# Graph layer on one core: edge products scaled by node on ScalarE and summed over types on VectorE, with the counts' reciprocals kept on chip

## The chip, the cores and the metric

One core of one Trainium2 chip runs the kernel. The metric is the device time of one execution in microseconds. Engines: TensorE (PE; its weight loads are PEld), VectorE (DVE), ScalarE (ACT), GpSimd (POOL) and SyncE (SP).

## The reference

A graph of 3125 nodes with 128 features, 50000 edges sorted by destination, 16 edge types and 8 node types:

```python
h = jnp.maximum(_layernorm(x, axis=-1), 0.0)
hW = einsum('nd,tdf->tnf', h, W_edge) + b_edge[:, None, :]
msg = hW[etypes, src]
counts = segment_sum(ones, dst * T + etypes)         # edges per node and type
agg = segment_sum(msg / counts[seg][:, None], dst)
hN = einsum('nd,tdf->tnf', h, W_node) + b_node[:, None, :]
x = x + relu(hN[ntypes, arange(N)] + agg)
```

So a node gets, for each edge type, the mean of the transformed features of its neighbours over edges of this type, then the sum over the 16 types.

## The kernel before

The weights are applied after the sum: for a destination n and a type t the kernel first sums h of the sources, S[feature, t, n], and then multiplies by W_edge[t]. Nodes are tiled in 25 blocks of 128 (NB; the last has 53), edges in 391 tiles of 128, two of them a pair (196 pairs).

**Preparation.** x is loaded and normalised; h, times 4096, is written to DRAM as a table of two float16 halves (h_table). Columns of source, destination and type are turned by TensorE. A flag tells whether the edges fit the fast path (they do in the drawn inputs; the slow path, the Else branches, doesn't run). Counts by type and node are made by small matmuls of one-hots into two SBUF tables of 16 rows, cnt_q[0] and cnt_q[1]. DVE adds them (line 990), takes their minimum with 1 for the biases (line 993, into bsel). SP writes the sum to DRAM (422) and loads it back as 128 rows of 400 (426); DVE makes the reciprocals (996, 998), and SP writes them to rc_table (428).

**Gathers.** POOL issues one indirect DMA for each tile of 128 edges: 128 rows of h_table into a slot of G (line 390). Before each, POOL waits until the third one before it has landed (NEAR = 3). G has slots for 35 pairs. The second tile of each eighth pair isn't gathered: DVE builds one-hots of its sources (`dve_fetch`, line 267), TensorE multiplies them by h (`pe_fetch`, line 276, in misc), and ACT copies the result to G (`act_fetch`, line 283).

**A pair.** DVE builds two one-hot matrices over (type, node in a window of 14 or 24) (`onehot`, line 964), TensorE multiplies the gathered rows by them (`sums`, line 693) into one of four banks acc, and DVE adds the window to S (`add`, line 973). S is a ring of four blocks.

**A block** is eight pairs (u or v counts them). At the end of block b, DVE multiplies the block's 16 x 128 columns of S by the reciprocals rcb, which SP has broadcast to 128 partitions (`sp_load_rc`, 1 MB, two buffers), into Sn (`dve_scale`, line 353). ACT then zeroes the columns of S (`act_zero`, line 309). In block b + 1, TensorE puts node and bias products into out_ps at v = 0 (`pe_out_node`, lines 328 and 330), adds the 16 edge products in the same accumulation at v = 2 and 3 (`pe_out_edge`, line 337), and DVE finishes at v = 5: maximum with 0, plus x (`dve_finish`, line 360); SP stores. For the node part ACT makes eight masked identities (`act_node`, line 296), TensorE multiplies h by them (`pe_node`, line 317, at v = 6), and ACT copies the result to hN (`act_node_out`, lines 303 and 304). An f32 matmul shows as two instructions.

Each engine runs its list in the order written, with semaphores between engines. ACT's order in a block is node_out(b), zero(b - 1), node(b + 1), fetch(b). Before the eighth pair TensorE waits for `fetched`.

Of the kernel before, what the change touches and what calls it, by code (L numbers as in the profile page):

```python
# [25 lines left out]
def gnn_layer(nc, x, src, dst, etype, ntype, w_edge, b_edge, w_node, b_node, out):  # L26
# [39 lines left out]
    RCW = NB * R * P // P  # L66

    h_table = nc.dram_tensor("h_table", (NB * P, 2 * D), F16, kind="Internal").ap()
    cnt_table = nc.dram_tensor("cnt_table", (NB, R, P), F32, kind="Internal").ap()
    rc_table = nc.dram_tensor("rc_table", (NB, R, P), F32, kind="Internal").ap()  # L70

    ctx = ExitStack()
    with ctx:
# [12 lines left out]
        union_a = sb("union_a", [P, 2 * R * P], F32)  # L86
        hf = union_a[:, 0:NB * D].rearrange("p (b d) -> p b d", d=D)
        Sn = union_a[:, :].rearrange("p (q t n) -> p q t n", q=2, t=R)
# [5 lines left out]
        cnt = cnt_q[0]  # L94
        rc_w = union_a[:, CN:CN + RCW]
        rcb = union_b[:, :].rearrange("p (q t n) -> p q t n", q=2, t=R)
# [60 lines left out]
        grc = sb("grc", [R, P], F32)  # L157
# [10 lines left out]
        out_ps = ps("out_ps", [P, P])  # L168
# [18 lines left out]
        cnt_moved = sem("cnt_moved")  # L187
# [20 lines left out]
        rc_stored = sem("rc_stored")  # L208
# [6 lines left out]
        rc_in = [sem("rc_in0"), sem("rc_in1")]  # L215
        scaled = sem("scaled")
        zeroed = sem("zeroed")
# [3 lines left out]
        out_mm = sem("out_mm")  # L221
# [17 lines left out]
        g_rcst = sem("g_rcst")  # L239
# [60 lines left out]
        def act_node_out(act, b, p):  # L300
            act.wait_ge(node_mm, b + 3)
            act.wait_ge(out_mm, b + 1)
# [19 lines left out]
        def pe_out_node(pe, b, p, into=None, rows=P):  # L322
            into = out_ps if into is None else into
            pe.wait_ge(hn_ready, b + 2)
            if into is out_ps:
                pe.wait_ge(fin, b + 2)
            for k in range(K):
                nc.tensor.matmul(into[0:rows, 0:D], hN[:, p, k, 0:rows], w_all[:, R + k, :],  # L328
                                 start=(k == 0), stop=False)
            nc.tensor.matmul(into[0:rows, 0:D], bs[0:40, p, 0:rows], bias[0:40, :], start=False, stop=False)  # L330

        def pe_out_edge(pe, b, p, half, into=None, rows=P):
            into = out_ps if into is None else into
            if half == 0:
                pe.wait_ge(scaled, b + 3)
            for t in range(half * R // 2, (half + 1) * R // 2):
                last = nc.tensor.matmul(into[0:rows, 0:D], Sn[:, p, t, 0:rows], w_all[:, t, :],  # L337
                                        start=False, stop=(t == R - 1))
            if half == 1:
                last.then_inc(out_mm, 1)  # L340

        def pe_out(pe, b, p):
            pe_out_node(pe, b, p)
            pe_out_edge(pe, b, p, 0)
            pe_out_edge(pe, b, p, 1)

        def dve_scale(dve, b, p, r, use, rows=P):
            dve.wait_ge(rc_in[p], (use + 1) * 16)
            dve.wait_ge(out_mm, b + 1)
            if rows == P:  # L350

                dve.wait_ge(zeroed, b + 1)
# [3 lines left out]
        def dve_finish(dve, b, p, result=None, rows=P):  # L356
            result = out_ps if result is None else result
            dve.wait_ge(out_mm, b + 3)
            dve.wait_ge(os_free, b + 1)
            nc.vector.scalar_tensor_tensor(os_[0:rows, p, :], result[0:rows, 0:D], 0.0,  # L360
# [37 lines left out]
        def _(sp):  # L398
# [18 lines left out]
            with sp.If(bad < 1):  # L417
# [3 lines left out]
                sp.wait_ge(cnt_ready, 1)  # L421
                sp.dma_start(cnt_table.rearrange("b t n -> t b n"),
                             cnt[:, 0:NB * P].rearrange("t (b n) -> t b n", n=P)).then_inc(cnt_moved, 16)
                sp.wait_ge(cnt_moved, 16)
                wide = "b t n -> (b t n)"
                sp.dma_start(rc_w, cnt_table.rearrange(wide).rearrange("(p c) -> p c", p=P)).then_inc(cnt_moved, 16)
                sp.wait_ge(rc_ready, 1)
                sp.dma_start(rc_table.rearrange(wide).rearrange("(p c) -> p c", p=P), rc_w).then_inc(rc_stored, 16)
                sp.wait_ge(rc_stored, 16)

                def body(i, first):
                    for g in range(4):
                        if not (first and g < 2):
                            sp_load_row(sp, 4 * i + g, g % 2)
                        sp_load_rc(sp, 4 * i + g, g % 2)
# [5 lines left out]
                sp_load_rc(sp, NB - 1, 0)  # L441
                for b in (NB - 3, NB - 2, NB - 1):
                    sp_store(sp, b, b % 2, b // 2, NLAST if b == NB - 1 else P)
            with sp.Else():
                def one(b, p, use, rows=P):
                    sp.wait_ge(g_rc, b + 1)
                    sp.dma_start(rc_table[bass.ds(b, 1)].rearrange("o t n -> (o t) n"),
                                 grc[:, :]).then_inc(g_rcst, 16)
                    sp.wait_ge(g_rcst, (b + 1) * 16)
                    sp_load_rc(sp, b, p)  # L450
# [68 lines left out]
        def _(act):  # L519
# [51 lines left out]
            for s in (zeroed, hn_ready, fetched):  # L571
                act.sem_inc(s, 1)
            act.wait_ge(consts, 6)
# [9 lines left out]
            with act.If(bad < 1):  # L583
# [15 lines left out]
                act.wait_ge(ind_ready, 1)  # L599

                def body(i, first):
# [10 lines left out]
                act_node_out(act, NB - 1, 0)  # L612
            with act.Else():
# [9 lines left out]
                def one(b, p):  # L623
# [3 lines left out]
                    act_node_out(act, b, p)  # L627
                    act_zero(act, b, p)
# [7 lines left out]
        def _(pe):  # L636
# [16 lines left out]
            for s in (node_mm, out_mm):  # L653
                pe.sem_inc(s, 2)
# [6 lines left out]
            with pe.If(bad < 1):  # L661
# [41 lines left out]
                pe_node(pe, 0, 0)  # L703

                def body(i, first):
                    for u in range(BODY):
# [27 lines left out]
                for b, p, into, rows in ((NB - 2, 1, out_ps, P), (NB - 1, 0, misc, NLAST)):  # L734
                    for half in range(2):
                        pe_out_edge(pe, b, p, half, into, rows)
            with pe.Else():
# [14 lines left out]
                def one(s, b, p):  # L752
                    pe.wait_ge(g_blk, b + 1)
                    tile(s, b * NT, True, False)
# [4 lines left out]
                    pe_out(pe, b, p)  # L759
# [8 lines left out]
        def _(dve):  # L768
# [142 lines left out]
            for s in (scaled, fin, os_free, row_used):  # L911
# [6 lines left out]
            def rc_of(rc, ind, count, steps_before, done):  # L918

                nc.vector.tensor_scalar(ind, count, 1.0, None, ALU.min).then_inc(cvec, 1)  # L920
                nc.vector.tensor_scalar(rc, count, 1.0, H_SCALE, ALU.max, ALU.mult).then_inc(cvec, 1)
                dve.wait_ge(cvec, steps_before + 2)
                nc.vector.reciprocal(rc, rc).then_inc(done, 1)

            with dve.If(bad < 1):
# [67 lines left out]
                nc.vector.tensor_scalar(bsel[0:R, :], cnt[:, 0:NB * P], 1.0, None, ALU.min).then_inc(ind_ready, 1)  # L993
                dve.wait_ge(count_set, 2)
                dve.wait_ge(cnt_moved, 32)
                nc.vector.tensor_scalar(rc_w, rc_w, 1.0, H_SCALE, ALU.max, ALU.mult).then_inc(cvec, 1)
                dve.wait_ge(cvec, 1)
                nc.vector.reciprocal(rc_w, rc_w).then_inc(rc_ready, 1)
# [37 lines left out]
                dve.wait_ge(s_add, LATE + ITERS * PER + 1)  # L1036
                dve_scale(dve, NB - 1, 0, 0, (NB - 1) // 2, NLAST)
# [77 lines left out]
```

## Time and profile before

| | us |
|---|---|
| median of 3 runs | 618.42 (615.21 to 619.84) |
| the profiled execution | 619.73 |
| its span, first to last instruction | 617.9 |
| busy: PE, DVE, ACT, POOL | 430.9, 363.0, 172.6, 409.7 |
| DMA: bytes moved, mean rate | 60.35 MB, 98 GB/s |
| mean granted TensorE clock | 0.905 |

The span has a preparation of some 70 us, a loop over 24 blocks, and the last block's end. A share of busy time is a mean over these stretches. The idle time of an engine costs only where the engine sets the end.

### The profile page before, as it was taken

Reading aid. Unit: us, or ns where it says so; the run is one execution under the profiler, and the core shown is the slowest. Engines: PE = TensorE matmul, PEld = TensorE weight load, DVE = VectorE, ACT = ScalarE, POOL = GpSimd, SP = SyncE. Lnnn points to the kernel's source line nnn. Section 1 sums busy time; section 2 is a strip of 40 time slices with the busy share of each in tenths; the row PEclk is TensorE's granted clock in tenths of the full one; section 3 lists DMA queues with packets and bytes.
Section 4 is the critical chain, followed back from the end, with each engine's and each line's share of the span. In section 5 each row is a group of like instructions: output and inputs, shape, how many; then the busy total and the mean of one; then the engine's idle time right before and its main releaser. Section 6 shows DMA issues by size and latency. Waiting matters only on the chain.

```text
span 617.9 us, 9756 instructions
## 1 busy us (share of the span) xinstructions
PE 430.9 (70%) x3143; PEld 349.6 (57%) x3143; DVE 363.0 (59%) x913; ACT 172.6 (28%) x402; POOL 409.7 (66%) x384
## 2 busy tenths in 40 slices
PE   0259849987688587686586576686676686686687
PEld 0259638866477366475465455464555475565467
DVE  6966778876645546545546545545646546546633
ACT  2922424433312303303303303303203303303300
POOL 8067875666776576766766775766766766777760
PEclk9999969997977977988988997978988977988989
DMA  5541154333323313313313313323323313313310
GB/s 150 151 106 53 45 187 144 119 113 112 126 55 105 116 51 111 123 53 108 118 54 112 123 52 108 101 66 111 96 76 116 119 56 108 120 54 109 114 55 13
DMA packets 32497, 60.35 MB, mean 98 GB/s; under 512 B 7416, under 2 KB 22836, under 8 KB 29236
## 3 DMA queue, kind: packets, MB, share of 16 engines
q1 hardware_dynamic: 19372, 34.83, 16.8%
q0 software_dynamic: 11776, 24.14, 13.5%
q10 hardware_dynamic: 1296, 0.71, 0.5%
q8 instruction: 28, 0.46, 0.3%
q14 instruction: 25, 0.20, 0.1%
HBM read 56.01 MB, written 3.65 MB: 97 GB/s over the span
## 4 chain that ended last, share of the span: by engine, by line
DMA 57%; issue 16%; PE 15%; POOL 7%; DVE 2%; ACT 1%; SPq 1%; POOLq 0%; DVEq 0%; ACTq 0%
DMA G<-h_table,src_t 56%; POOL G L390 7%; PE out_ps L337 6%; PE acc L693 5%; PE misc L276 2%; DMA xs<-in_x_dram 1%; PE out_ps L328 1%; ACT union_a L543 1%; PE misc L337 1%; SPq L402 1%; POOLq L505 0%; DVE bsel L907 0%; PE misc L328 0%; PE node_ps L317 0%; PE out_ps L330 0%
## 5 line engine op out<-in xcount | busy, mean ns | idle before, releaser
L390 POOL DMA_INDIRECT G<-h_table,src_t x368 | 396.2, 1077 | 190.8 <-DMA G<-h_table,src_t 114.6
L693 PE MATMUL acc<-oh,G 128*128 128x384 f16 (+1 forms) x784 | 146.8, 319 | 150.8 <-issue 97.4
L973 DVE TENSOR_TENSOR S<-S,acc 128x384 f32 x196 | 108.4, 553 | 205.3 <-PE acc L693 204.9
L693 PEld LDWEIGHTS acc<-oh,G 128*128 128x128 f16 x784 | 74.2, 104 | 214.0 <-issue 137.7
L337 PE MATMUL out_ps<-w_all,union_a 128*128 128x128 f32 x768 | 117.6, 319 | 0.0
L337 PEld LDWEIGHTS out_ps<-w_all,union_a 128*128 128x128 f32 x768 | 113.8, 235 | 0.7
L964 DVE TENSOR_SCALAR oh<-iota,seg 128x224 f16<-128x224 f16 (+1 forms) x396 | 102.6, 312 | 9.8 <-issue 9.8
L283 ACT ACTIVATE G<-misc 128x256 f16<-128x256 f32 x24 | 9.2, 383 | 314.3 <-PE misc L276 299.9
L276 PE MATMUL misc<-hh,union_c 128*128 128x256 f16 x600 | 78.3, 275 | 0.0
L276 PEld LDWEIGHTS misc<-hh,union_c 128*128 128x128 f16 x600 | 59.1, 99 | 5.6
L296 ACT ACTIVATE dg<-id,wmask 128x128 f16<-128x128 f16 x200 | 60.7, 386 | 0.0
L309 ACT ACTIVATE S<-zcol 128x2048 f32<-128x2048 f32 x23 | 43.9, 1909 | 59.2 <-DVE union_a L353 59.2
L353 DVE TENSOR_TENSOR union_a<-S,union_b 128x2048 f32<-128x2048 f32 (+1 forms) x25 | 56.1, 2245 | 0.9
L267 DVE TENSOR_TENSOR union_c<-src_r,union_d 128x1024 f16<-128x1024 f16 (+1 forms) x72 | 51.0, 709 | 2.5
L328 PE MATMUL out_ps<-w_all,hN 128*128 128x128 f32 x384 | 51.1, 290 | 0.0
L328 PEld LDWEIGHTS out_ps<-w_all,hN 128*128 128x128 f32 x384 | 48.7, 206 | 0.0
L673 PE MATMUL acc<-union_c 128*16 128x44 f16 x392 | 31.0, 256 | 6.9 <-DVE union_c L931 6.9
L673 PEld LDWEIGHTS acc<-union_c 128*16 128x16 f16 x392 | 30.8, 114 | 7.0 <-DVE union_c L931 7.0
L317 PE MATMUL node_ps<-dg,hh 128*128 128x512 f16 x100 | 26.5, 389 | 0.0
L304 ACT ACTIVATE hN<-node_ps 128x1024 f32<-128x1024 f32 x25 | 25.0, 1000 | 0.0
L641 PE MATMUL acc<-id,union_b 128*128 128x128 f32 x12 | 2.8, 423 | 17.1 <-DVE union_b L837 17.1
L317 PEld LDWEIGHTS node_ps<-dg,hh 128*128 128x128 f16 x100 | 10.0, 100 | 6.8 <-issue 0.6
(97 smaller groups left out, 172.2 us busy)
## 6 DMA issues: line engine op xcount, KB each, us to landing
union_b<-rc_table SPq DMA_DIRECT2D x25, 1024.0 KB, 4.8
G<-h_table,src_t POOLq DMA_INDIRECT x368, 2.5
h_table<-hh SPq DMA_DIRECT2D x5, 320.0 KB, 2.6
src_row<-in_src_dram SPq DMA_DIRECT2D x24, 64.0 KB, 3.0
out_dram<-os SPq DMA_DIRECT2D x24, 64.0 KB
xs<-in_x_dram SPq DMA_DIRECT2D x4, 320.0 KB, 5.4
w_all<-in_L_gnn_W_node_dram SPq DMA_DIRECT2D x1, 512.0 KB
xs<-in_x_dram SPq DMA_DIRECT2D x1, 256.0 KB
```

The costliest lines, as they stand in the source:

```text
L267: nc.vector.tensor_tensor(fetch[:, first:end, :], src_r16[:, p:p + 1, :].to_broadcast([P, end - first, P]), node_of[:, first:end, :], ALU. ...
L276: last = nc.tensor.matmul(misc[:, 0:2 * D], fetch[:, k, :], hh[:, k, :], start=(k == 0), stop=(k == NB - 1))
L296: last = nc.scalar.activation(dg[:, p, k, :], id16[:, :], ACT.Copy, scale=wmask[:, bass.ds(b, 1), k])
L309: nc.scalar.activation(S[:, :, r * P:(r + 1) * P], zeros3, ACT.Copy).then_inc(zeroed, 1)
L328: nc.tensor.matmul(into[0:rows, 0:D], hN[:, p, k, 0:rows], w_all[:, R + k, :], start=(k == 0), stop=False)
L337: last = nc.tensor.matmul(into[0:rows, 0:D], Sn[:, p, t, 0:rows], w_all[:, t, :], start=False, stop=(t == R - 1))
L353: nc.vector.tensor_tensor(Sn[:, p, :, 0:rows], S[:, :, r * P:r * P + rows], rcb[:, p, :, 0:rows], ALU.mult).then_inc(scaled, 1)
L390: nc.gpsimd.indirect_dma_start(out=G[:, slot, :], out_offset=None, in_=h_table[:, :], in_offset=bass.IndirectOffsetOnAxis(ap=index, axis=0 ...
L673: last = nc.tensor.matmul(bank[0:R, v * WQ:(v + 1) * WQ], tcnt[:, q, :, 4 * v + a], ncnt[:, q, :, 4 * v + a], start=(a == 0), stop=(a == 3))
L693: last = nc.tensor.matmul(window[:, :, 0:w], G[:, 2 * g_slot + a, part * D:(part + 1) * D], oh[:, o, a, 0:R * w].rearrange("p (t n) -> p t ...
L964: last = nc.vector.tensor_scalar(oh[:, o, a, 0:width], iota_w[:, 0:width], cols[:, a:a + 1], None, ALU.is_equal)
L973: nc.vector.tensor_tensor(span, span, acc[bank][:, 0:R * W].rearrange("p (t n) -> p t n", n=W), ALU.add).then_inc(s_add, 1)
```

## The change

Scaling by a count's reciprocal is moved behind the product with the weights. The output of an edge product has nodes on its partitions, so the reciprocal is a scale per partition, rc[:, b * 16 + t]. TensorE multiplies S itself, without the copy Sn, and each type's product stays apart: four parts of four types (TQ), in turn in the banks misc and out_ps, after the node part (PARTS_O = 5). ACT copies each product with its scale to Y (17 rows of 128: 16 types and the node part), and DVE sums the 17 rows and finishes in the next pair. The counts are turned on TensorE into the layout of rc and DVE makes the reciprocals from there; the tables in DRAM and the broadcasts go. ACT's order becomes node_out(b), node(b + 1), scale(b - 1), zero(b - 1), fetch(b).

```diff
-        def sp_load_rc(sp, b, p):
-            sp.wait_ge(scaled, b + 1)
-            sp.dma_start(rcb[:, p, :, :].rearrange("p t n -> p (t n)"),
-                         rc_table[bass.ds(b, 1)].rearrange("o t n -> o (t n)").to_broadcast([P, R * P])
-                         ).then_inc(rc_in[p], 16)
@@ pe_fetch, part 0
                 pe.wait_ge(fetched, b + 1)
+                pe.wait_ge(scaled, PARTS_O * b + 1)
@@
+        def act_scale(act, b, p, rows=P):
+            for k in range(PARTS_O):
+                act.wait_ge(part_mm, PARTS_O * (b + 2) + k + 1)
+                if k == 0:
+                    act.wait_ge(summed, b + 1)
+                for j in range(TQ if k else 1):
+                    t = (k - 1) * TQ + j if k else R
+                    last = nc.scalar.activation(Y[0:rows, p, t, :], part_ps[k % 2][0:rows, j * D:(j + 1) * D], ACT.Copy,
+                                                scale=rc[0:rows, bass.ds(b * R + t, 1)] if k else 1.0)
+                last.then_inc(scaled, 1)
+
         def act_zero(act, b, r):
-            act.wait_ge(scaled, b + 3)
+            act.wait_ge(part_mm, PARTS_O * (b + 3))
@@
+        def pe_part_free(pe, b, k):
+            pe.wait_ge(scaled, PARTS_O * b + (2, 1, 3, 4, 5)[k])
...
+        def pe_edges(pe, b, r, k, adds, rows=P):
+            if k == 1:
+                pe.wait_ge(s_add, adds)
+            pe_part_free(pe, b, k)
+            for j in range(TQ):
+                t = (k - 1) * TQ + j
+                last = nc.tensor.matmul(part_ps[k % 2][0:rows, j * D:(j + 1) * D], S[:, t, r * P:r * P + rows],
+                                        w_all[:, t, :], start=True, stop=True)
+            last.then_inc(part_mm, 1)
+
+        def dve_sum(dve, b, p, rows=P):
+            dve.wait_ge(scaled, PARTS_O * (b + 1) + 2)
+            dve.wait_ge(fin, b + 2)
+            nc.vector.tensor_reduce(total[0:rows, :], Y[0:rows, p, :, :].rearrange("p t f -> p f t"),
+                                    AX.X, ALU.add).then_inc(summed, 1)
@@ dve_scale
-            nc.vector.tensor_tensor(Sn[:, p, :, 0:rows], S[:, :, r * P:r * P + rows], rcb[:, p, :, 0:rows],
-                                    ALU.mult).then_inc(scaled, 1)
@@ dve_finish
-            nc.vector.scalar_tensor_tensor(os_[0:rows, p, :], result[0:rows, 0:D], 0.0,
+            nc.vector.scalar_tensor_tensor(os_[0:rows, p, :], total[0:rows, :], 0.0,
@@ SP: the three table transfers of the preparation go, and sp_load_rc in each block
@@ ACT, a block
                         act_node_out(act, b, g % 2)
+                        act_node(act, b + 1, (g + 1) % 2)
                         if not (first and g == 0):
+                            act_scale(act, b - 1, (g - 1) % 2)
                             act_zero(act, b - 1, (g - 1) % 4)
-                        act_node(act, b + 1, (g + 1) % 2)
                         act_fetch(act, b)
@@ TensorE, preparation
+                for b in range(NB):
+                    for half in range(2):
+                        last = nc.tensor.matmul(out_ps[:, b * R:(b + 1) * R], cnt_q[half][:, b * P:(b + 1) * P],
+                                                id32[0:R, 0:R], start=(half == 0), stop=(half == 1))
+                last.then_inc(cnt_turned, 1)
+                pe.wait_ge(rc_ready, 1)
@@ TensorE, a block
-                        if v == 2 and before:
-                            pe_out_edge(pe, 4 * i + g - 1, (g - 1) % 2, 0)
-                        if v == 3 and before:
-                            pe_out_edge(pe, 4 * i + g - 1, (g - 1) % 2, 1)
-                        if v in (4, 5, 6):
-                            pe_fetch(pe, 4 * i + g, v - 4)
+                        if v in (1, 2, 3, 4) and before:
+                            pe_edges(pe, 4 * i + g - 1, (g - 1) % 4, v, adds_upto(pair - v - 1))
+                        if v == 4:
+                            pe_fetch(pe, 4 * i + g, 0)
+                        if v == 5:
+                            pe_fetch(pe, 4 * i + g, 1)
+                            pe_fetch(pe, 4 * i + g, 2)
@@ TensorE, the end: the last block's node part moves behind the edges of the block before it
                 pe_out_node(pe, NB - 2, 1)
-                pe_out_node(pe, NB - 1, 0, misc, NLAST)
                 sums(PAIRS - 1, (PAIRS - 1) % 4, slot_of(PAIRS - 1), 0,
                      LATE + (ITERS - 1) * PER + BODY - 3)
...
+                for k in range(1, PARTS_O):
+                    pe_edges(pe, NB - 2, (NB - 2) % 4, k, adds_upto(PAIRS - 2))
+                pe_out_node(pe, NB - 1, 0, NLAST)
+                for k in range(1, PARTS_O):
+                    pe_edges(pe, NB - 1, (NB - 1) % 4, k, adds_upto(PAIRS - 1), NLAST)
@@ DVE, preparation
-                nc.vector.tensor_tensor(cnt[:, 0:NB * P], cnt[:, 0:NB * P], cnt_q[1][:, 0:NB * P],
+                nc.vector.tensor_tensor(bsel[0:R, :], cnt_q[0][:, 0:NB * P], cnt_q[1][:, 0:NB * P],
                                         ALU.add).then_inc(cnt_ready, 1)
...
+                dve.wait_ge(cnt_turned, 1)
+                rc_of(rc[:, :], out_ps[:, 0:NB * R], 0, rc_ready)
@@ DVE, a block
                         if v == PPB - 1:
-                            dve.wait_ge(s_add, n0 + done)
-                            dve_scale(dve, 4 * i + g, g % 2, g, 2 * i + g // 2)
-                        if v == 5 and not (first and g == 0):
+                            dve.wait_ge(zeroed, 4 * i + g + 1)
+                        if v == 6 and not (first and g == 0):
+                            dve_sum(dve, 4 * i + g - 1, (g - 1) % 2)
+                        if v == 7 and not (first and g == 0):
                             dve_finish(dve, 4 * i + g - 1, (g - 1) % 2)
```

## Rows read from the trace of the kernel before

**Rows 1.** The page, chain that ended last: shares of the span by engine.

```profile
DMA 57%; issue 16%; PE 15%; POOL 7%; DVE 2%; ACT 1%; SPq 1%; POOLq 0%; DVEq 0%; ACTq 0%
```

**Rows 2.** The page: busy us by engine; the gathers' group (busy, mean ns, idle before).

```profile
PE 430.9 (70%) x3143; PEld 349.6 (57%) x3143; DVE 363.0 (59%) x913; ACT 172.6 (28%) x402; POOL 409.7 (66%) x384
...
L390 POOL DMA_INDIRECT G<-h_table,src_t x368 | 396.2, 1077 | 190.8 <-DMA G<-h_table,src_t 114.6
```

**Rows 3.** The gather line alone: count, ns min/median/max, first and last start.

```profile
L390 POOL DMA_INDIRECT G<-h_table,src_t x368: 938/944/4467, 30.2 to 600.4; - x184
```

**Rows 4.** Timeline (start us, us, instruction, idle before it), one block's break.

```profile
301.31 0.94 POOL L390 DMA_INDIRECT G<-h_table,src_t  x1 [0.31 <-issue]
...
302.53 2.29 DVE L353 TENSOR_TENSOR union_a<-S,union_b 128x2048 f32<-128x2048 f32 x1
...
303.08 2.55 POOL L390 DMA_INDIRECT G<-h_table,src_t  x1 [0.83 <-DMA G<-h_table,src_t]
...
304.85 0.33 SPq L247 DMA_DIRECT2D union_b<-rc_table  x1
...
310.54 0.94 POOL L390 DMA_INDIRECT G<-h_table,src_t  x1 [2.22 <-DMA G<-h_table,src_t]
```

**Rows 5.** Timeline of POOL: first and last gather of either kind of loss.

```profile
94.72 0.94 POOL L390 DMA_INDIRECT G<-h_table,src_t  x1 [3.17 <-DMA G<-h_table,src_t]
95.97 2.57 POOL L390 DMA_INDIRECT G<-h_table,src_t  x1 [0.30 <-issue]
...
581.77 1.89 POOL L390 DMA_INDIRECT G<-h_table,src_t  x1 [0.30 <-DMA G<-h_table,src_t]
...
588.77 0.94 POOL L390 DMA_INDIRECT G<-h_table,src_t  x1 [2.44 <-DMA G<-h_table,src_t]
```

**Rows 6.** Timeline: gathers beside other kinds of DVE work, in the preparation.

```profile
31.63 2.52 POOL L390 DMA_INDIRECT G<-h_table,src_t  x1 [0.30 <-issue]
...
32.15 1.87 DVE L907 TENSOR_SCALAR bsel<-G,kcol 8x3200 f32<-8x3200 int32 x1
...
73.90 4.47 POOL L390 DMA_INDIRECT G<-h_table,src_t  x1 [0.30 <-DMA G<-h_table,src_t]
...
82.73 2.65 DVE L998 RECIPROCAL union_a<-union_a 128x400 f32<-128x400 f32 x1
83.82 0.94 POOL L390 DMA_INDIRECT G<-h_table,src_t  x1 [0.30 <-DMA G<-h_table,src_t]
```

**Rows 7.** Stretches: length, busy PE, PEld, DVE, ACT, POOL; clock, DMA, GB/s.

```profile
85.30:141.00 55.70, 50.28 (x383) 40.55 (x384) 46.65 (x122) 19.14 (x39) 36.53 (x33) 0.95 0.43 146
...
163.00:582.00 419.00, 294.58 (x2010) 234.45 (x2011) 228.39 (x549) 105.16 (x216) 289.31 (x272) 0.89 0.29 94
```

**Rows 8.** DMA issues: count, KB each, us from issue to landing.

```profile
union_b<-rc_table SPq DMA_DIRECT2D x25, 1024.0 KB, 4.8
```

**Rows 9.** Timelines and groups: instructions nearest to the added ones.

```profile
28.49 1.27 DVE L887 TENSOR_REDUCE nviol<-hN 128x1 f32<-128x1076 f32 x1
...
L360 DVE SCALAR_TENSOR_TENSOR os<-out_ps,xs 128x128 f32<-128x128 f32 x24 | 6.8, 284 | 1.9 <-PE out_ps L337 1.9
...
306.67 2.43 ACT L296 ACTIVATE dg<-id,wmask 128x128 f16<-128x128 f16 x8
...
L543 ACT ACTIVATE union_a<-xs,nmr,rstd 128x128 f32<-128x128 f32 x20 | 8.0, 480 | 1.7 <-DVE nmr L814 1.7
...
L309 ACT ACTIVATE S<-zcol 128x2048 f32<-128x2048 f32 x23 | 43.9, 1909 | 59.2 <-DVE union_a L353 59.2
...
305.03 0.49 PE L330 MATMUL out_ps<-bias,bs 40*128 40x128 f32 x2
```

**Rows 10.** Timeline of the end: node part, edge parts and last finish.

```profile
601.95 1.96 PE L328 MATMUL out_ps<-w_all,hN 128*128 128x128 f32 x16
...
607.02 3.75 PE L337 MATMUL out_ps<-w_all,union_a 128*128 128x128 f32 x32
...
614.43 0.28 DVE L360 SCALAR_TENSOR_TENSOR os<-misc,xs 53x128 f32<-53x128 f32 x1 [3.34 <-PE misc L337]
```

More of the change, by code:

```diff
@@ L65, in gnn_layer @@
     CN = NB * P + WQ
-    RCW = NB * R * P // P
+    PARTS_O = 5
+    TQ = R // (PARTS_O - 1)
+    assert NB * R <= 512 and TQ * D <= 512
     h_table = nc.dram_tensor("h_table", (NB * P, 2 * D), F16, kind="Internal").ap()
-    cnt_table = nc.dram_tensor("cnt_table", (NB, R, P), F32, kind="Internal").ap()
-    rc_table = nc.dram_tensor("rc_table", (NB, R, P), F32, kind="Internal").ap()
     ctx = ExitStack()
@@ L320, in pe_node, with pe_out_node @@
             last.then_inc(node_mm, 1)
-        def pe_out_node(pe, b, p, into=None, rows=P):
-            into = out_ps if into is None else into
+        def pe_part_free(pe, b, k):
+            pe.wait_ge(scaled, PARTS_O * b + (2, 1, 3, 4, 5)[k])
+        def pe_out_node(pe, b, p, rows=P):
             pe.wait_ge(hn_ready, b + 2)
-            if into is out_ps:
-                pe.wait_ge(fin, b + 2)
+            pe_part_free(pe, b, 0)
             for k in range(K):
-                nc.tensor.matmul(into[0:rows, 0:D], hN[:, p, k, 0:rows], w_all[:, R + k, :],
+                nc.tensor.matmul(out_ps[0:rows, 0:D], hN[:, p, k, 0:rows], w_all[:, R + k, :],
@@ L329, in pe_out_node @@
                                  start=(k == 0), stop=False)
[L330 to L340, printed above, removed]
@@ L356, in dve_finish @@
-        def dve_finish(dve, b, p, result=None, rows=P):
-            result = out_ps if result is None else result
-            dve.wait_ge(out_mm, b + 3)
+            nc.tensor.matmul(out_ps[0:rows, 0:D], bs[0:40, p, 0:rows], bias[0:40, :],
+                             start=False, stop=True).then_inc(part_mm, 1)
+        def pe_edges(pe, b, r, k, adds, rows=P):
[7 more added lines that the diff above has]
+            last.then_inc(part_mm, 1)
@@ L359, in dve_finish @@
+        def dve_sum(dve, b, p, rows=P):
[3 more added lines that the diff above has]
+                                    AX.X, ALU.add).then_inc(summed, 1)
+        def dve_finish(dve, b, p, rows=P):
+            dve.wait_ge(summed, b + 3)
             dve.wait_ge(os_free, b + 1)
-            nc.vector.scalar_tensor_tensor(os_[0:rows, p, :], result[0:rows, 0:D], 0.0,
+            nc.vector.scalar_tensor_tensor(os_[0:rows, p, :], total[0:rows, :], 0.0,
@@ L572, in _ @@
                 act.sem_inc(s, 1)
+            act.sem_inc(scaled, 2)
             act.wait_ge(consts, 6)
@@ L599, in _ @@
                 act.wait_ge(ind_ready, 1)
+                act.wait_ge(rc_ready, 1)
                 def body(i, first):
@@ L612, in _ @@
                 act_node_out(act, NB - 1, 0)
+                act_scale(act, NB - 2, 1)
+                act_scale(act, NB - 1, 0, NLAST)
             with act.Else():
@@ L652, in _ @@
             pe.wait_ge(src_ready, 1)
-            for s in (node_mm, out_mm):
-                pe.sem_inc(s, 2)
+            pe.sem_inc(node_mm, 2)
+            pe.sem_inc(part_mm, 2 * PARTS_O)
             pe.sem_inc(fetch_mm, 1)
@@ L703, in _, with adds_upto @@
                 pe_node(pe, 0, 0)
+                for b in range(NB):
[4 more added lines that the diff above has]
+                pe.wait_ge(rc_ready, 1)
+                def adds_upto(pair):
+                    return pair + 1 + 2 * (max(pair - LATE, 0) // BODY)
                 def body(i, first):
@@ L753, in one @@
                     pe.wait_ge(g_blk, b + 1)
+                    pe.wait_ge(scaled, PARTS_O * b + 1)
                     tile(s, b * NT, True, False)
@@ L758, in one @@
                     pe_node(pe, b, p)
-                    pe_out(pe, b, p)
+                    pe.wait_ge(g_cnt, b + 1)
+                    pe_part_free(pe, b, 0)
+                    nc.tensor.matmul(out_ps[:, 0:R], gcnt[:, :], id32[0:R, 0:R],
+                                     start=True, stop=True).then_inc(g_turned, 1)
+                    pe.wait_ge(g_rc, b + 1)
+                    pe_out_node(pe, b, p)
+                    for k in range(1, PARTS_O):
+                        pe_edges(pe, b, p, k, 4 * b + 4)
                 for s in range(0, NB - 1, SEG):
@@ L910, in _ @@
             dve.sem_inc(mask_ready, 1)
-            for s in (scaled, fin, os_free, row_used):
+            for s in (summed, fin, os_free, row_used):
                 dve.sem_inc(s, 2)
@@ L1079, in one @@
                                               ).then_inc(s_add, 1)
-                    rc_of(grc[:, :], bsel[0:R, bass.ds(b * P, P)], misc[0:R, 0:P], 2 * b, g_rc)
+                    nc.vector.tensor_scalar(bsel[0:R, bass.ds(b * P, P)], misc[0:R, 0:P], 1.0, None,
+                                            ALU.min).then_inc(cvec, 1)
+                    nc.vector.tensor_copy(gcnt[:, :], misc[0:R, 0:P]).then_inc(g_cnt, 1)
+                    dve.wait_ge(g_turned, b + 1)
+                    rc_of(grc[:, :], out_ps[:, 0:R], 3 * b + 1, cvec)
+                    dve.wait_ge(cvec, 3 * b + 3)
+                    nc.vector.tensor_copy(rc[:, bass.ds(b * R, R)], grc[:, :]).then_inc(g_rc, 1)
                     dve.wait_ge(s_add, 4 * b + 4)
```

75 lines of the change are left out of this document (22 added, 53 removed).

## The prediction

> **What bounds the kernel now.** I read the profile in five steps. First the chain that ended last: most of it is the landing of gathered rows (G), and TensorE holds 15% [rows 1]. Second, the gather line as a group: 368 gathers on POOL, 1077 ns each on average with 190.8 us of idle time before them [rows 2], but 944 ns at the median [rows 3]. A gather waits only for the landing of the third one before it (NEAR) and, far back, for a free slot of G; so POOL runs by its own cadence: 0.94 us and 0.30 us of idle, 1.247 us from one to the next when nothing is late. Then 368 would take 459 us. The first starts at 30.2 us and the last at 600.4 [rows 3], 111 us more.
>
> Third, where the cadence breaks, in one block of eight pairs (15 gathers) [rows 4]. The DVE multiply of line 353 runs from 302.53 to 304.82; the gather due at 302.55 starts at 303.08 and takes 2.55 us, ending 0.8 us after the multiply. Measured from end to end that is 2.13 us over the cadence. Then SP issues the broadcast of the reciprocals (1 MB), and three gathers later POOL waits until 310.54, 1.91 us over it, because the gather blocked before lands behind the broadcast. Both happen in nearly every block. The first and the last case stand in [rows 5]; measured in the same way, 23 gathers that overlap line 353 lose 42.2 us together, and 24 that wait after a broadcast lose 46.5 us. Some 13 to 17 us more lie in small losses, a preparation stall of 3.5 us at 73.9 among them.
>
> Fourth, is the cause of the long gather really line 353, and which kind of DVE work does it? [rows 6] Line 907 reads one SBUF tensor at 0.58 ns per element (1.87 us for 3200), and a gather beside it ends 0.13 us after it, at 2.52 us. The reciprocal of line 998 takes 2.65 us for 400 elements, and the gather of 83.82, which starts and ends in it, takes its normal 0.94 us. So a fast instruction on one SBUF tensor or one with two SBUF inputs blocks a gather; a slow one with one SBUF input did not.
>
> Fifth, the stretches [rows 7]: from 85.3 to 141.0, four blocks with gathers in hand, a block took 13.9 us; that is the pace of TensorE and DVE without POOL. Later a block takes 419/19 = 22.05 us, with TensorE busy for 294.6 of the 419 us.
>
> **The change, part by part.** (1) The 25 broadcasts go, and the three table transfers. SP has only loads and stores of 64 KB left [rows 8]. All 46.5 us of landing waits go.
>
> (2) The multiply on DVE (2.29 us) goes and a reduction over 17 rows of 128 comes: 2176 elements. The one reduction in the trace takes 1.27 us for 1076, 1.18 ns each [rows 9], so 2.4 to 2.6 us; I take 2.4. DVE's work per block stays near 228.4/19 = 12.0 us. It reads one SBUF tensor at the slow rate, like the reciprocal, so I expect it not to block gathers: 42.2 us go. The bounds are zero and 44 us of stall kept (2.4/2.29 of 42.2). The Trainium skill's page "SBUF — State Buffer", section "Who interferes with whom", says that on trn2 a reduction has no 2-port mode and never contends with GpSimd; the reciprocal's row agrees for the nearest kind. The same section reports that a `tensor_tensor` did not stall such transfers; by that line 353 would be innocent and its share would stay (rival A); the row of 303.08 is against it. The finishing instruction now has both inputs in SBUF, where one was PSUM: 0.28 us, 24 times [rows 9], from nothing to 6.7 us if each hits a gather's start. I take 2 us.
>
> (3) ACT gets 17 scaled copies of 128 columns per block. With a scale by a pointer, eight copies of 128 columns of f16 take 2.43 us, 0.30 each; with scale and bias in f32 one has a length of 0.48 [rows 9]. I take 0.30, bounds 0.2 and 0.48: 5.1 us per block (3.4 to 8.2). ACT does 105.2/19 = 5.5 us now, so 10.6 us (9 to 14), below the 18.7 us that 15 gathers need. Zeroing moves behind the scaling, with the fetched rows' copy queued behind both. The copy is due at the eighth pair. After the fourth edge part ACT needs 1.2 + 1.9 us for scaling and zeroing [rows 9]; TensorE in this time does two fetch parts and a pair (over 3 us). Hidden, and if it were not, TensorE would slip, not POOL.
>
> (4) TensorE does the same 768 edge instructions, straight from S. Two banks alternate, so parts 3 and 4 wait for the scaling of parts 1 and 2. A part takes 3.75/4 = 0.93 us [rows 10], its scaling 1.2, with a pair of 0.55 between parts: ACT keeps up within 0.1 us. TensorE's 13.9 us per block become 14 to 15, under 18.7.
>
> (5) Preparation: the counts are turned by 50 f32 matmuls (100 instructions with K = 16), nearest the bias row at 0.15 to 0.25 us for each instruction [rows 9], so 12 to 24 us from about 74 us on, and then 0.4 and 2.65 us on DVE. The loop starts at 89 to 101 us where it is 85.3 now. Cover: POOL goes on and banks gathers; POOL is at its 22nd pair at 90 us (42 gathers), TensorE at its third, and eight pairs take 18.7 us there and 14.5 here, so it has caught up after 19/(8/14.5 − 8/18.7) = 154 us, at about 245 us; without this cover it would cost its 4 to 16 us. The blocking sum and minimum on DVE stay (the 3.5 us).
>
> (6) The tail. From the last gather's start [rows 3] to the end it is 17.5 us now. After it, the last block but one needs ACT's four parts of 1.2 us (to 10.4 us after that start), then the node part of the last block may write its bank (1.96 + 0.49 us) [rows 9, 10], then four parts gated by scaling (5.8), the reduction (2.4), finishing 0.3 and 3.2 us of store: 24.8 us, so +7.3. The late item is the last block's node part, which now lies behind the scaling.
>
> Sum: 600.4 − 46.5 − 42.2 + 2 = 513.7 for the last gather's start, + 24.8 = 538.5 of span. The profiled run is 619.7 for a span of 617.9 and the median is 618.4, 1.3 less: 538.5 + 1.8 − 1.3 = **539 us**. Own range 526 to 556: below, small losses of 10 us and the 2 us go; above, the finish hits each time (+5), gathers hit the two-input compares of line 267 in other phases (+5), dearer scaling and reduction at the end (+7).
>
> **Rivals.** (A) The long gathers stay, since the reduction blocks them as the multiply does, or since the multiply never did. For it: 2176 f32 elements stride through SBUF and no row shows a reduction beside a gather. Against: the reciprocal, and 23 gathers that end with the multiply. 539 + 42.2 to 44 = 581 to 583 us. The page's rule on reductions speaks against this rival, its report on `tensor_tensor` for it.
>
> (B) TensorE and ACT take turns on the two banks and become the bound. If nothing of the 17 copies overlapped, a block would be 13.9 + 5.1 = 19.0 us; 90 + 24 × 19.0 + 24.8 + 0.5 = 571 us. It decides from (513.7 − 90)/24 = 17.7 us per block. For it: ACT's long queue in one order. Against: ACT is at 28% [rows 2] and each part has a pair and 0.93 us of matmuls as cover.
>
> (C) The landing waits aren't the broadcasts' doing: only the multiply's share comes, 617.9 − 42.2 + 2 + 7.3 + 0.5 = 585.5 us. Against: the wait follows the broadcast each time.
>
> (D) Slower: the strided reduction makes DVE the bound. DVE has 12.0 − 2.3 = 9.7 us of other work per block; 625 us or more needs (625 − 25 − 90)/24 = 21.2 us, so a reduction of 11.5 us, 5.3 ns for each element. The contiguous row says 1.18; the dearest DVE row, the reciprocal, has 6.6, and at that DVE needs 24.1 us and the kernel 90 + 578 + 25 = 693 us. The Trainium skill's page "VectorE: DVE Perf Modes", section "Rules for kernel authors", calls the reduction the slowest DVE operation, at the 1x rate and to be restructured on a hot path; by its rate the sum stays as it is, since 1x is what the contiguous row shows.
>
> **How the numbers follow.** Forecast 0.76, A 0.09, B 0.07, C 0.04, D 0.04. The range 520 to 580 holds nearly all of the forecast and B, 0.8 or a little over; A at 581 to 583 lies just outside. One per cent is about what a measurement of this kernel can tell from no change. Every case but D is faster by over 1%; between D and the others little falls within 1%.
>
> **What would show it.** Gathers of 2.5 us gone, mean near 0.99 us (A: 24 long ones that end with the reduction). POOL's waits of over 1.5 us gone (C: they stay). Reduction 2.4 to 2.6 us (D: over 11). Scaled copies spaced 0.30 us. TensorE waits for POOL's gathers from about 245 us on (B: for ACT to the end). Last gather at 514 us and 24.8 us after it. The forecast is wrong if the small losses, at 13 to 17 us now, grow to tens, or if the last gather starts before 505 us.

## The result and the profile after

| | before | after |
|---|---|---|
| median, us | 618.76 (10 runs) | 561.52 (9 runs) |
| ratio | | 0.9065 (0.9036 to 0.9095) |
| span of the profiled execution, us | 617.9 | 556.4 |
| last gather starts at, us | 600.4 [rows 3] | 530.5 |
| from there to the end, us | 17.5 | 25.9 |

The kernel is 9.4% faster; 539 us was forecast, with 520 to 580 as the range. The narrower range of the forecast itself, 526 to 556 us, is missed by 5.5 us. Ratios below are of fast runs alone, and so is the median of the kernel with the added reduction, one of whose four runs was slow (569.4 us). The page of the changed kernel, busy time by engine, and the groups that matter (busy, mean ns, idle time before):

```profile
PE 415.3 (75%) x3243; PEld 339.8 (61%) x3243; DVE 400.1 (72%) x913; ACT 289.7 (52%) x827; POOL 380.3 (68%) x384
...
L394 POOL DMA_INDIRECT G<-h_table,src_t x368 | 366.8, 997 | 150.3 <-DMA G<-h_table,src_t 87.2
...
L358 DVE TENSOR_REDUCE total<-union_a 128x128 f32<-128x2176 f32 (+1 forms) x25 | 97.2, 3887 | 7.6 <-ACT union_a L313 7.6
L313 ACT ACTIVATE union_a<-misc,rc 128x128 f32<-128x128 f32 (+1 forms) x200 | 57.0, 367 | 76.5 <-PE misc L351 76.5
```

Against [rows 2], POOL's 368 gathers are busy for 29.4 us less and idle for 40.5 us less: 69.9 us, which is what the last gather's start came forward by (600.4 − 530.5). The end grew by 8.4 us; 69.9 − 8.4 is the 61.5 us of the span. So the whole gain is in the stream of gathers.

The block that answers to [rows 4], in the timeline of the changed kernel (start, us, instruction, idle before):

```profile
448.99 0.38 ACT L281 ACTIVATE G<-misc 128x256 f16<-128x256 f32 x1 [0.36 <-PE misc L274]
...
450.28 0.95 POOL L394 DMA_INDIRECT G<-h_table,src_t  x1 [0.30 <-DMA G<-h_table,src_t]
...
450.34 3.88 DVE L358 TENSOR_REDUCE total<-union_a 128x128 f32<-128x2176 f32 x1
...
451.53 0.95 POOL L394 DMA_INDIRECT G<-h_table,src_t  x1 [0.30 <-issue]
...
452.78 0.94 POOL L394 DMA_INDIRECT G<-h_table,src_t  x1 [0.30 <-DMA G<-h_table,src_t]
...
454.03 0.95 POOL L394 DMA_INDIRECT G<-h_table,src_t  x1 [0.31 <-DMA G<-h_table,src_t]
```

Three gathers start within the reduction and a fourth 0.06 us ahead of it, at the cadence of 1.25 us and of normal length. Over the whole trace 64 gathers start within a reduction, and none takes more than 0.947 us. What is left of breaks is small. I split POOL's loss after 96 us, over the 0.944 us and 0.30 us of an undisturbed gather, into idle time and length (summed over all its rows from there on):

| kernel, loss in us after 96 us | idle time | length |
|---|---|---|
| before | 58.4 | 40.1 |
| changed | 19.5 | 12.7 |

And two of the small breaks, from the same timeline: a gather that waits for a landing that comes a little late, and one that is longer beside a compare of two SBUF tensors.

```profile
296.71 1.26 POOL L394 DMA_INDIRECT G<-h_table,src_t  x1 [0.30 <-DMA G<-h_table,src_t]
298.03 0.67 DVE L264 TENSOR_TENSOR union_c<-src_r,union_d 128x1024 f16<-128x1024 f16 x1
298.27 1.25 POOL L394 DMA_INDIRECT G<-h_table,src_t  x1 [0.30 <-DMA G<-h_table,src_t]
...
441.54 0.94 POOL L394 DMA_INDIRECT G<-h_table,src_t  x1 [0.82 <-DMA G<-h_table,src_t]
```

The preparation, and the end, of the changed kernel:

```profile
92.83 0.57 DVE L932 TENSOR_SCALAR rc<-out_ps 128x400 f32<-128x400 f32 x1 [14.25 <-PE out_ps L699]
93.44 2.65 DVE L934 RECIPROCAL rc<-rc 128x400 f32<-128x400 f32 x1
...
541.27 3.88 DVE L358 TENSOR_REDUCE total<-union_a 128x128 f32<-128x2176 f32 x1 [3.90 <-ACT union_a L313]
...
541.38 1.92 PE L340 MATMUL out_ps<-w_all,hN 128*53 128x128 f32 x16 [1.32 <-ACT union_a L313]
...
548.00 1.12 ACT L313 ACTIVATE union_a<-out_ps,rc 53x128 f32<-53x128 f32 x4
549.16 3.78 DVE L358 TENSOR_REDUCE total<-union_a 53x128 f32<-53x2176 f32 x1 [3.68 <-ACT union_a L313]
552.97 0.28 DVE L364 SCALAR_TENSOR_TENSOR os<-total,xs 53x128 f32<-53x128 f32 x1
```

Counts are turned until 92.8 us and the loop starts at 96.1. At the end the last node part (line 340) waits for ACT, as forecast, and the last reduction takes 3.78 us.

### The profile page after: what moved, and what is told of

It reads as the page before. It is cut to its first block, busy times and chain, and to the rows that moved or that the text cites. A ratio compares the mean times of both kernels' runs of the same rounds, so it can differ in the third digit from the quotient of the medians.

```text
span 556.4 us, 10380 instructions
## 1 busy us (share of the span) xinstructions
PE 415.3 (75%) x3243; PEld 339.8 (61%) x3243; DVE 400.1 (72%) x913; ACT 289.7 (52%) x827; POOL 380.3 (68%) x384
## 4 chain that ended last, share of the span: by engine, by line
DMA 40%; PE 32%; issue 12%; DVE 5%; POOL 5%; ACT 2%; SPq 1%; DVEq 0%; POOLq 0%; ACTq 0%
DMA G<-h_table,src_t 38%; PE acc L686 8%; PE acc L666 6%; POOL G L394 5%; PE misc L274 5%; PE misc L351 3%; PE out_ps L699 3%; PE out_ps L340 3%; PE out_ps L351 3%; DVE total L358 2%; DMA xs<-in_x_dram 2%; ACT union_a L313 1%; ACT union_a L530 1%; PE node_ps L327 1%; SPq L406 1%
## 5 line engine op out<-in xcount | busy, mean ns | idle before, releaser
L394 POOL DMA_INDIRECT G<-h_table,src_t x368 | 366.8, 997 | 150.3 <-DMA G<-h_table,src_t 87.2
L358 DVE TENSOR_REDUCE total<-union_a 128x128 f32<-128x2176 f32 (+1 forms) x25 | 97.2, 3887 | 7.6 <-ACT union_a L313 7.6
L313 ACT ACTIVATE union_a<-misc,rc 128x128 f32<-128x128 f32 (+1 forms) x200 | 57.0, 367 | 76.5 <-PE misc L351 76.5
L313 ACT ACTIVATE union_a<-out_ps,rc 128x128 f32<-128x128 f32 (+1 forms) x200 | 57.0, 368 | 47.1 <-PE out_ps L351 47.1
L294 ACT ACTIVATE dg<-id,wmask 128x128 f16<-128x128 f16 x200 | 60.8, 389 | 0.0
L351 PE MATMUL misc<-w_all,S 128*128 128x128 f32 (+1 forms) x400 | 56.0, 284 | 6.2 <-DVE S L984 5.6
L351 PEld LDWEIGHTS misc<-w_all,S 128*128 128x128 f32 (+1 forms) x400 | 49.9, 194 | 8.7 <-DVE S L984 7.3
L351 PE MATMUL out_ps<-w_all,S 128*128 128x128 f32 (+1 forms) x400 | 53.7, 277 | 0.0
L340 PE MATMUL out_ps<-w_all,hN 128*128 128x128 f32 (+1 forms) x400 | 49.0, 276 | 1.3 <-ACT union_a L313 1.3
L351 PEld LDWEIGHTS out_ps<-w_all,S 128*128 128x128 f32 (+1 forms) x400 | 48.7, 190 | 0.3 <-ACT union_a L313 0.2
L340 PEld LDWEIGHTS out_ps<-w_all,hN 128*128 128x128 f32 (+1 forms) x400 | 46.5, 189 | 1.5 <-issue 1.5
```

The costliest lines, as they stand in the source:

```text
L294: last = nc.scalar.activation(dg[:, p, k, :], id16[:, :], ACT.Copy, scale=wmask[:, bass.ds(b, 1), k])
L313: last = nc.scalar.activation(Y[0:rows, p, t, :], part_ps[k % 2][0:rows, j * D:(j + 1) * D], ACT.Copy, scale=rc[0:rows, bass.ds(b * R + t, ...
L340: nc.tensor.matmul(out_ps[0:rows, 0:D], hN[:, p, k, 0:rows], w_all[:, R + k, :], start=(k == 0), stop=False)
L351: last = nc.tensor.matmul(part_ps[k % 2][0:rows, j * D:(j + 1) * D], S[:, t, r * P:r * P + rows], w_all[:, t, :], start=True, stop=True)
L358: nc.vector.tensor_reduce(total[0:rows, :], Y[0:rows, p, :, :].rearrange("p t f -> p f t"), AX.X, ALU.add).then_inc(summed, 1)
L394: nc.gpsimd.indirect_dma_start(out=G[:, slot, :], out_offset=None, in_=h_table[:, :], in_offset=bass.IndirectOffsetOnAxis(ap=index, axis=0 ...
```

## Experiments

The theory: the gain is the sum of two things that held POOL's gathers, the broadcasts (late landings) and the multiply of two SBUF tensors (blocked issue). The rivals: one of them does the whole, or DVE's time does, or the reduction would block too. Each kernel was timed beside the kernel before on its chip.

**Broadcasts, taken away alone and put back alone.** In the kernel before:

```diff
+            types = R if not isinstance(b, int) or b < 2 else 1
-            sp.dma_start(rcb[:, p, :, :]...
+            sp.dma_start(rcb[:, p, 0:types, :]...
```

> The kernel before, but from the third block on a broadcast brings one type's reciprocals (64 KB) in place of 16 (1 MB); the other 15 keep those of the first blocks, so the scaling is left wrong. Theory (the broadcasts make the landing waits): 24 waits of 1.6 to 2.1 us go, 618.8 - 46 = 573 us, and the 23 long gathers beside the multiply stay. Rival (the late landing comes from the gather that the multiply blocks, whatever SP loads): 605 to 619 us.

Measured: 583.3 us against 620.2, ratio 0.941 (0.936 to 0.946). POOL's idle loss fell from 58.4 to 26.5 us, its length loss stayed (38.8, from 40.1).

In the changed kernel:

```diff
+        def sp_load_back(sp, b):
+            sp.wait_ge(zeroed, b + 2)
...
+            sp.dma_start(union_b[:, (b % 2) * R * P:(b % 2 + 1) * R * P],
+                         x[0:R, :].rearrange("(o r) d -> o (r d)", o=1).to_broadcast([P, R * P])).then_inc(back, 16)
```

> The changed kernel with a broadcast of 1 MB put back in each of 23 blocks (rows of x into memory that nobody reads), sent by SP when the block's zeroing is done. Theory: about 2 us of landing wait comes back for each, 561.5 + 46 = 607 us, with no long gather. Rival (a broadcast delays only the gathers that the multiply has made late): +0 to +20, 562 to 581 us.

Measured: 603.2 us, ratio 0.975 (0.970 to 0.980), so 42 to 45 us over the changed kernel. The timeline of this kernel, after one broadcast:

```profile
263.88 0.33 SPq L289 DMA_DIRECT2D union_b<-in_x_dram  x1
264.26 0.44 SPq L294 DMA_DIRECT2D out_dram<-os  x1
264.96 0.95 POOL L402 DMA_INDIRECT G<-h_table,src_t  x1 [0.30 <-DMA G<-h_table,src_t]
266.21 0.95 POOL L402 DMA_INDIRECT G<-h_table,src_t  x1 [0.30 <-issue]
269.39 0.33 SPq L253 DMA_DIRECT2D src_row<-in_src_dram  x1
269.87 0.94 POOL L402 DMA_INDIRECT G<-h_table,src_t  x1 [2.71 <-DMA G<-h_table,src_t]
```

No gather is long here, and POOL still waits 2.4 us for a landing. Idle loss rose from 19.5 to 60.8 us, length stayed (12.6). The rival that only gathers delayed by the multiply suffer from a broadcast falls. Alone in the kernel before, the removal gave 37 us, not 46: part of the wait comes back as small ones. Waits of under 1.2 us over the 0.30 sum to 10.1 us in the kernel before and to 18.1 us without the large broadcasts (after 96 us, without the three late gathers of the last section).

**The multiply, put back alone, beside a reduction of the same length.** At the place where the scaling stood, in two kernels:

```diff
                             dve.wait_ge(zeroed, 4 * i + g + 1)
+                            nc.vector.tensor_tensor(union_b[:, 0:R * P].rearrange("p (t n) -> p t n", n=P),
+                                                    w_all[:, 0:R, :], w_all[:, K:R + K, :], ALU.mult)
```

```diff
                             dve.wait_ge(zeroed, 4 * i + g + 1)
+                            nc.vector.tensor_reduce(gcol[:, 5:6], w_all[:, 0:R, :].rearrange("p t n -> p (t n)"),
+                                                    AX.X, ALU.add)
```

> The changed kernel with one multiply of two SBUF tensors of 128 x 2048 more on DVE in each block, of 2.29 us, at the place where the scaling stood; its result isn't used. Theory (such a multiply blocks gathers): 23 or 24 gathers grow to about 2.5 us, 1.8 us lost for each, 561.5 + 42 = 603 us. Rival (only DVE's time matters): as the run with one input.

> The changed kernel with one reduction of 128 x 2048 over contiguous columns of one SBUF tensor more on DVE in each block (2.4 us by the row of the one reduction in the preparation), at the same place as the multiply of the run beside it; its result isn't used. Theory (one input at the slow rate blocks no gather): gathers stay at 0.94 us, 561 to 565 us, the first blocks' period grows from 14.7 to 17 us and hides. Rival (a reduction blocks too, or DVE's added time is what costs): 590 to 605 us.

Measured: 596.6 us with the multiply, ratio 0.963 (0.959 to 0.968), and 562.6 with the reduction, ratio 0.913 (0.905 to 0.920). They take 2.27 and 2.26 us on the same engine in the same place. The timeline with the multiply:

```profile
311.63 0.94 POOL L394 DMA_INDIRECT G<-h_table,src_t  x1 [0.30 <-DMA G<-h_table,src_t]
312.88 3.27 POOL L394 DMA_INDIRECT G<-h_table,src_t  x1 [0.30 <-issue]
313.11 2.23 DVE L1037 TENSOR_TENSOR union_b<-w_all 128x2048 f32<-128x2048 f32 x1
316.46 0.97 POOL L394 DMA_INDIRECT G<-h_table,src_t  x1 [0.31 <-issue]
```

and with the added reduction:

```profile
312.92 0.95 POOL L394 DMA_INDIRECT G<-h_table,src_t  x1 [0.30 <-DMA G<-h_table,src_t]
314.17 0.94 POOL L394 DMA_INDIRECT G<-h_table,src_t  x1 [0.30 <-DMA G<-h_table,src_t]
314.42 2.27 DVE L1037 TENSOR_REDUCE gcol<-w_all 128x1 f32<-128x2048 f32 x1
315.42 0.94 POOL L394 DMA_INDIRECT G<-h_table,src_t  x1 [0.30 <-DMA G<-h_table,src_t]
```

The gather beside the multiply ends 0.81 us after it (316.15 and 315.34), as in [rows 4]; beside the reduction it is untouched. Length loss is 51.1 us with the multiply and 12.3 with the reduction, against 12.7. The 1 to 4 us of the added reduction are of DVE's time, or of the chip; this wasn't told apart (idle loss is 23.2 us with it, against 19.5).

The two added instructions differ in their output too: the multiply writes 2048 elements per partition and the reduction one. A pair in the changed kernel keeps the output, the operation and the length the same, and changes only where the second input lies. Line 1028 adds two parts of S, both in SBUF; line 984 adds a bank of PSUM (acc) to S:

```profile
213.59 0.56 DVE L1028 TENSOR_TENSOR S<-S 128x384 f32<-128x384 f32 x1
213.67 1.30 POOL L394 DMA_INDIRECT G<-h_table,src_t  x1 [0.30 <-DMA G<-h_table,src_t]
...
219.11 0.55 DVE L984 TENSOR_TENSOR S<-S,acc 128x384 f32 x1
219.21 0.94 POOL L394 DMA_INDIRECT G<-h_table,src_t  x1 [0.30 <-DMA G<-h_table,src_t]
```

The gather in line 1028 ends 0.82 us after it, as beside the long multiply. In the kernel before, 69 gathers start within an add of S and acc, and none takes more than 0.947 us. So it is the second SBUF input that blocks the gather, and not what the instruction writes.

The Trainium skill's page "SBUF — State Buffer", section "Who interferes with whom", reports that a `tensor_tensor` did not stall transfers issued by GpSimd. For these gathers that does not hold: 23 of them take over 1.7 us beside the multiply. The same section's rule, that a DVE instruction with two SBUF inputs contends with a GpSimd instruction that reads SBUF, agrees with the two pairs of rows; a gather reads its row numbers (src_t) from SBUF.

**What the small losses are.** Two kernels, one in which a landing may be 1.25 us later, one with small compares:

```diff
-    NEAR = 3
+    NEAR = 4
```

```diff
+            if isinstance(b, int) and b > 0:
+                end = first + 1
             nc.vector.tensor_tensor(fetch[:, first:end, :],
```

> The changed kernel with NEAR = 4: a gather waits for the fourth one before it. In the changed kernel POOL loses 19.5 us after 96 us by waits over its 0.30 us, most of them under 1 us. If these are landings a little later than 3.75 us, they go: 19 us less, 543 us. If more gathers under way make each landing later, or if the waits are for something else (instructions), 555 to 565 us.

> The changed kernel, where from the second block on the three compares of two SBUF tensors that pick the fetched rows (0.67 to 0.76 us) write 128 columns in place of 1024 or 1152: the rows fetched for each eighth pair are wrong, all else is computed. If the gathers that take 1.1 to 1.5 us (12.7 us together) are blocked by these compares, 10 to 13 us go, 550 us. If not, 561 us.

Measured: 539.6 us with NEAR = 4, ratio 0.869 (0.865 to 0.873): idle loss falls from 19.5 to 2.8 us, length stays at 12.7. The last gather starts at 510.6. Small compares: 552.8 us, ratio 0.891 (0.886 to 0.895): length loss falls from 12.7 to 3.7 us, idle rises to 23.4. So landings some tenths later than 3.75 us cost 17 us in the changed kernel. The compares cost 9 us of length, of which 4 came back as waits when they were made small: the time fell by 6 to 9 us, less than the 10 to 13 expected.

> The kernel before with NEAR = 4. A landing held back by the broadcast may be 1.25 us later before POOL waits. If the 20 us that NEAR = 4 gave the changed kernel came from small late landings alone, it gives more here, since 24 broadcasts cost 1.6 to 2.1 us each: 24 x 1.25 = 30 us and the small ones, 618 - 35 = 583 us; the multiply's 42 us stay. If more gathers in flight queue behind the broadcast, 600 us or more.

Measured (the same edit in the kernel before): 579.8 us, ratio 0.934 (0.931 to 0.937). Idle loss falls from 58.4 to 20.3 us, length stays (39.7). So NEAR = 4 takes 1.25 us off each broadcast's wait and most small ones too, and leaves the multiply's blocks.

**The reduction's length.**

```diff
-        Y = union_a[:, :].rearrange("p (q t f) -> p q t f", q=2, t=R + 1)
+        Y = union_a[:, :].rearrange("p (q f t) -> p q t f", q=2, t=R + 1)
```

> The changed kernel with Y laid out with the 17 types innermost, so the reduction reads contiguous elements and ACT writes every 17th. If the stride of 512 bytes makes the reduction slow (3.88 us where 2.4 to 2.6 was forecast), it falls to about 2.6 us, the catch-up gets 1.3 us per block faster, and only the end gains, 1 to 3 us: 559 us. If the many outputs (128 sums in place of one) make it slow, 3.9 us stays and 561 us. If ACT's scattered writes are dearer, the scaled copies grow beyond 0.29 us each.

Measured: 557.9 us, ratio 0.898 (0.893 to 0.904). The groups of this kernel:

```profile
L313 ACT ACTIVATE union_a<-misc,rc 128x128 f32<-128x128 f32 x192 | 60.5, 475 | 63.1 <-PE misc L351 62.0 <-issue 1.1
...
L358 DVE TENSOR_REDUCE total<-union_a 128x128 f32<-128x2176 f32 x24 | 57.9, 2412 | 4.6 <-ACT union_a L313 4.6
```

The reduction falls from 3.89 to 2.41 us, 1.11 ns per element, so the stride of 512 bytes cost 1.5 us. ACT's copies, which now write every 17th element, grow in length from 0.37 to 0.475 us, but four of them take 1.26 us against 1.14, so one still follows the other after 0.26 us. The end is 24.1 us in place of 25.9.

**Is the preparation hidden?**

```diff
-                for b in range(NB):
+                for b in list(range(NB)) * 2:
```

> The changed kernel with the 50 matmuls that turn the counts done twice: 18.6 us more ahead of the loop. Theory (gathers are banked, TensorE has slack to catch up): the loop starts at 115 us in place of 96, has caught up by about 290 us in place of 208, and the time stays at 561 to 563 us. Rival (the preparation isn't hidden, or TensorE has no such slack): 570 to 580 us.

Measured: 557.5 us, ratio 0.895 (0.890 to 0.900). The reciprocals come 21 us later:

```profile
114.77 2.65 DVE L934 RECIPROCAL rc<-rc 128x400 f32<-128x400 f32 x1
```

Blocks last 14.7 to 15.5 us until 289.6 us and 18.5 to 21.6 after; the last gather starts at 530.8, as without it (530.5). Hidden.

**The changed kernel again, and versions that beat it.**

> The changed kernel unaltered, to stand beside the others on this chip: 558 to 562 us. The runs with the contiguous reduction and with the counts turned twice gave 557.9 and 557.5 us in another call; if this one gives 558 too, they differ from it by nothing.

Measured: 558.5 us, ratio 0.900 (0.896 to 0.905), so the contiguous reduction and the doubled turning differ from it by nothing that can be told.

> The changed kernel with NEAR = 4 and Y with the types innermost. NEAR = 4 alone: 539.6 us. The reduction of 2.41 in place of 3.89 us is hidden in each block and saves about 1.5 us at the end: 538 us. If the two gains interfere (phases of compares and gathers), 536 to 545.

Measured: 535.0 us, ratio 0.860 (0.857 to 0.864). That is 4.5 us under the run with NEAR = 4 alone, where 1.5 was expected; that run was on another chip. The end is 2.0 us shorter (24.1 and 26.1).

```diff
                 pe_out_node(pe, NB - 2, 1)
+                for k in (1, 2):
+                    pe_edges(pe, NB - 2, (NB - 2) % 4, k, adds_upto(PAIRS - 2))
                 sums(PAIRS - 1, ...
-                for k in range(1, PARTS_O):
+                for k in (3, 4):
                     pe_edges(pe, NB - 2, ...
```

> As the run with NEAR = 4 and types innermost, and at the end TensorE does two of the four edge parts of the last block but one ahead of the last pair's sums. ACT begins scaling them about 1 us sooner, and the last node part waits for ACT, so the end is shorter by 0.5 to 1.5 us: 537 us. If ACT's order sets the end otherwise, no difference.

Measured: 533.4 us, ratio 0.860 (0.856 to 0.863); its end is 23.5 us in place of 24.1, within the noise. The best version is 14% under the kernel before, and 25 us under the changed kernel on the same chip.

## Why the prediction came out as it did

**Right: what bounds, and both causes.** POOL's cadence set the time before and sets it after. The broadcast's landing waits and the multiply's blocks went with the two things named; each was put back alone and cost 42 to 45 us and 35 to 38 us. The two costs don't simply add up: together they are 77 to 83 us, and the last gather came forward by 69.9. The rule that the Trainium skill's page "SBUF — State Buffer", section "Who interferes with whom", gives for reductions agrees with the gathers of 0.94 us beside them. Rivals A, B, C and D fell: no long gathers; 14.7 to 15.7 us per block while gathers were in hand and 20.1 us after (530.65 − 208.74 over 16 blocks); no broadcast waits; DVE at 72%.

**Failed: the size of what stays.** "600.4 − 46.5 − 42.2 + 2 = 513.7 for the last gather's start" came out at 530.5, 16.8 us later. Of the 22.5 us between 539 and 561.5, these are 16.8, the end is 1.1, and 4.5 lie between the profiled run and the median: the sum put the median 1.3 us under the profiled run, and it came 3.2 us over it (558.3). So the time fell outside the forecast's own range, and its own sign of being wrong ("if the small losses, at 13 to 17 us now, grow to tens") was met. The range of 520 to 580 held because it was drawn wide enough for rival B as well.

The small losses were misread first. The prediction counts 111 us over the cadence, and its terms for them (42.2, 46.5 and 13 to 17) add up to 102 to 106. Worked out alike from first to last gather, without the stall of the preparation, the kernel before has 109.4 − 88.7 = 20.7 us and the changed kernel 38.8, so 18.1 more. The rows of the kernel before show that about half of this growth is none. Measured from end to end, the 42.2 us took in idle time that was not the multiply's: 33.4 us are the added length of 22 gathers, 5.0 us the waits of the gathers at 209.18 and 374.50, which are late in each kernel (last section), and 3.8 us small waits ahead of blocked gathers, such as the 0.53 at 303.08. These 8.8 us had no reason to go.

The other 9 us are real growth. After 96 us, gathers of under 1.7 us lose 8.3 us of length in the kernel before and 12.7 in the changed one; small compares took 9.0 of this away, so the prediction's "+5" for other phases of the compares, an upper bound, is about what came. Waits of under 1.2 us over the 0.30 grew from 10.1 to 12.8 us. A gather that waits for the third before it has 3.75 us from start to start and a landing takes 2.5 at the median; NEAR = 4 shows what this lack of slack costs the changed kernel: 16.7 us of idle loss. I read the growth of the waits as small delays that used to fall into the two long breaks per block. The runs bear this out only in part: these waits grew when the broadcasts were made small in the kernel before (18.1 us), but put back into the changed kernel neither the broadcasts (16.0) nor the multiply (13.5) made them fewer. Why they grow stays open.

**Failed: two durations.** The reduction was put at 2.4 to 2.6 us and took 3.89 (1.79 ns per element); the one row was for contiguous elements, and its rate held for contiguous elements alone (1.11 with the types innermost). Hidden in a block, it made the end 1.5 us longer. The catch-up was forecast for 245 us and was over at about 209, at two pairs between POOL and TensorE: the first 14 pairs, without output work, took 22.8 us, and POOL lost time to its small breaks meanwhile (83 gathers in 112.6 us, 1.36 us each).

**Right, with its size.** The end: 24.8 us forecast (its terms add up to 24.6), 25.9 measured, of which 1.5 is the reduction. Scaled copies: four in 1.14 us, 0.29 each, against 0.30. Loop start: 96 us, in 89 to 101. Turning: 19 us (73.5 to 92.7), in 12 to 24. Mean gather: 0.997 us against 0.99. The finish with two SBUF inputs: I had taken 2 us; gathers made longer beside it sum to about 0.8 us in POOL's timeline.

## What to carry to other kernels

When an engine that issues gathers sets the time, price every DVE instruction by what it does to that engine's issue. Here one with two SBUF inputs held a gather until 0.82 us after its own end, and one with a single SBUF input at the slow rate (the reductions, 2.3 and 3.9 us long, and the reciprocal) did not; a fast one with a single SBUF input did in the preparation [rows 6]. Large transfers beside small gathers cost by what they add to a landing less the slack that the wait depth gives: with 1.25 us more slack, the kernel before waited 38 us less. When large breaks go, don't count on the small ones staying as they were, and try one more transfer in flight: here it gave 20 to 40 us.

## What was unexpected in the hardware

The 114th, 220th and 326th gather, 106 apart, are late in each kernel, though they start at other times. In the changed kernel:

```profile
190.32 1.01 POOL L394 DMA_INDIRECT G<-h_table,src_t  x1 [3.56 <-issue]
...
332.78 0.94 POOL L394 DMA_INDIRECT G<-h_table,src_t  x1 [1.79 <-PE acc L686]
```

and the third of them at 475.6, with 2.04 us over its 0.30. In the kernel before they stand at 209.18, 374.50 and 537.67 us, the first within a multiply and the second just behind one, so that I booked them to it. With NEAR = 4 they shrink (1.22 us over the 0.30 at the second, under 0.9 at the others), which fits a late landing of an earlier gather; the trace names no releaser for most of these waits, and what they are stays open. The other surprise is the rate of a strided reduction: 1.79 ns per element at a stride of 512 bytes and 1.11 at 4, while ACT's writing with a stride of 68 bytes made a copy longer by 0.11 us and left the time between copies as it was.
